# Layer norms 2 to 4 of a transformer kernel turned by halves inside the neighbouring stages, and its low-rank stage reordered

**Profile.** How to read it: one execution, slowest core, us unless ns; L and a number is a source line. 1 busy time by engine, 2 the same in 40 slices (tenths; PEclk the granted TensorE clock), 3 DMA queues, 4 the chain that set the end, 5 groups by cost and what they waited for, 6 DMA issues and landing times.

```text
span 2580.6 us, 39558 instructions
## 1 busy us (share of the span) xinstructions
PE 2457.2 (95%) x13371; PEld 2087.6 (81%) x13371; DVE 1302.9 (50%) x2997; ACT 933.3 (36%) x2495; POOL 732.0 (28%) x434
## 2 busy tenths in 40 slices
PE   5999899999999999977799999999999999998997
PEld 3788788988888888866688888888888888875665
DVE  6444444444444444464544444444444444468775
ACT  2111343444444444440133333333333333326772
POOL 4244423222322223221211221111111121125770
PEclk9999899999999999988899999999999999998998
DMA  3110221111211112101111111111111111100000
GB/s 112 56 43 33 90 74 57 49 65 49 81 49 63 51 49 81 49 25 43 41 35 43 43 43 49 44 43 43 43 43 43 43 43 43 50 9 1 1 1 33
DMA packets 36976, 119.49 MB, mean 46 GB/s; under 512 B 4920, under 2 KB 7352, under 8 KB 36928
## 3 DMA queue, kind: packets, MB, share of 16 engines
q1 hardware_dynamic: 36928, 118.88, 13.3%
HBM read 116.76 MB, written 2.10 MB: 46 GB/s over the span
## 4 chain that ended last, share of the span: by engine, by line
PE 88%; DVE 6%; issue 2%; POOL 2%; ACT 1%; SPq 0%; DMA 0%; POOLq 0%; DVEq 0%; ACTq 0%
PE pj L521 18%; PE pj L522 18%; PE pj L523 18%; PE ou L521 7%; PE ou L523 6%; PE ou L522 6%; PE sc L655 2%; PE sc L757 2%; PE pv L766 2%; PE pv L671 2%; DVE probs L1257 1%; PE tp L872 1%; PE tp L662 1%; PE sc L521 1%; POOL w_lo L393 1%
## 5 line engine op out<-in xcount | busy, mean ns | idle before, releaser
L385 POOL TENSOR_TENSOR w_lo<-raw,w_hi 128x1024 fp32r<-128x1024 f32 x144 | 344.3, 2391 | 1451.7 <-ACT w_hi L968 1451.7
L521 PE MATMUL pj<-xt_hi,w_hi 128*128 128x512 f32 (+2 forms) x1296 | 519.3, 401 | 7.7 <-POOL w_lo L393 2.4
L522 PE MATMUL pj<-xt_lo,w_hi 128*128 128x512 f32 (+2 forms) x1296 | 502.4, 388 | 0.0
L523 PE MATMUL pj<-xt_hi,w_lo 128*128 128x512 f32 (+2 forms) x1296 | 501.7, 387 | 0.0
L521 PEld LDWEIGHTS pj<-xt_hi,w_hi 128*128 128x128 f32 x1296 | 246.6, 190 | 54.4 <-issue 6.2
L521 PE MATMUL ou<-w_hi,act_hi 128*128 128x512 f32 x684 | 275.3, 402 | 12.9 <-DVE act_lo L1495 4.8
L523 PEld LDWEIGHTS pj<-xt_hi,w_lo 128*128 128x128 f32 x1296 | 245.4, 189 | 49.8
L1216 DVE TENSOR_TENSOR x<-x,ou 128x512 f32<-128x512 f32 (+1 forms) x200 | 136.3, 685 | 285.8 <-PE ou L523 285.8
L522 PEld LDWEIGHTS pj<-xt_lo,w_hi 128*128 128x128 f32 x1296 | 246.6, 190 | 42.0
L523 PE MATMUL ou<-w_hi,act_lo 128*128 128x512 f32 x684 | 268.7, 393 | 0.0
L522 PE MATMUL ou<-w_lo,act_hi 128*128 128x512 f32 x684 | 268.1, 392 | 0.0
(11 more groups left out here) (247 smaller groups left out, 4891.6 us busy)
## 6 DMA issues: line engine op xcount, KB each, us to landing
raw<-in_l1a_w SPq DMA_DIRECT2D x80, 512.0 KB, 4.6
raw<-in_l0x_w SPq DMA_DIRECT2D x64, 512.0 KB, 3.9
side<-in_side SPq DMA_DIRECT2D x32, 512.0 KB, 3.8
raw<-in_ffn_w SPq DMA_DIRECT2D x15, 512.0 KB, 3.4
raw<-in_l1x_w SPq DMA_DIRECT2D x7, 512.0 KB, 3.7
raw<-in_l0f_w SPq DMA_DIRECT2D x6, 512.0 KB, 4.0
raw<-in_taylor_w SPq DMA_DIRECT2D x5, 512.0 KB, 6.8
x<-in_x SPq DMA_DIRECT2D x2, 1024.0 KB, 6.6
```

What stands on the lines that cost most here:

```text
L385: pool.tensor_tensor(WL[:, s, :], RAW[:, s, :], f32(WH[:, s, :]), ALU.subtract).then_inc(w_ready[s], 1)
L521: pe.matmul(out, wh, xh, start=first, stop=False)
L522: pe.matmul(out, wh, xl, start=False, stop=False)
L523: return pe.matmul(out, wl, xh, start=False, stop=last)
```

**Timings so far.**

- median of three runs: 2581.75 us
- the profiled execution, its own time: 2582.41 us
- its span in the trace: 2580.6 us
- mean granted TensorE clock: 0.978
- TensorE matmul busy: 2457.2 us (95%)
- VectorE busy: 1302.9 us (50%)
- ScalarE busy: 933.3 us (36%)
- GpSimd busy: 732.0 us (28%)
- chain that ended last, TensorE's share: 88%

**Computes.**

```python
x = x + _L0_attn_ref(_layernorm(x), ...)    # "taylor" and "ffn"
x = x + _L0_xattn_ref(_layernorm(x), ...)   # "l0x": cross-attention, 32 heads
x = x + _L0_ffn_ref(_layernorm(x), ...)     # "l0f": base and low-rank experts
x = x + _L1_attn_ref(_layernorm(x), ...)    # "l1a": decayed attention, 32 heads
x = x + _L1_xattn_ref(_layernorm(x), ...)   # "l1x"
x = x + _L1_ffn_ref(_layernorm(x), ...)     # "l1f"

def _L0_ffn_ref(x, W_org, lora_down, lora_up, lora_keys, Wq):
    base = jnp.einsum('bsi,oi->bso', x, W_org)
    q = jnp.einsum('bi,ki->bk', x.mean(axis=1), Wq)
    scores = jnp.einsum('bk,ek->be', q, lora_keys) / math.sqrt(K)
    coeffs = jax.nn.softmax(scores, axis=-1)
    h = jnp.einsum('bsi,eir->bser', x, lora_down)
    delta = jnp.einsum('be,bser,ero->bso', coeffs, h, lora_up)
    return base + delta * (SCALE * MULTIPLIER)
```

**Change tried.**

- Norms 1, 2 and 3 are done by halves of four batches. Rows are turned into the two score banks (`sc`) instead of the projection banks (`turn_rows`, `rows_hi`, `row_lo`). The first half is turned between the last outputs of the stage before; the second half of norms 1 and 3 follows the second and third projection of the next stage's first half.
- The last half of cross-attention is written out, with norm 2's first half and the base products of batches 0 to 2 in it; the other base products stand between and after the turns of the second half and between the steps of the router. Base products use the projection banks.
- The row sums for the router are taken from each turned bank (`XM`) instead of over all of `xt_hi` and `xt_lo` at the end.
- Low-rank: the four down products of both halves come first (eight groups of `act_hi`/`act_lo` instead of four), then the up products of both halves, with norm 3's first half turned between the last ones.
- Weight slots, their loads and their splits are renumbered to match; in the loops of the stages the order of the work is as before.

```diff
+            def turn_rows(l, batches):
+                for b in batches:
+                    pe.wait_ge(ln_x, B * l + b + 1)
+                    if LT[l] + b >= 2:
+                        pe.wait_ge(lt_done, LT[l] + b - 1)
+                    for c in range(KC):
+                        last = pe.transpose(sc[b % 2][:, c * P:(c + 1) * P], PR[:, 2 + b % 2, c * P:(c + 1) * P], IDN[:])
+                    last.then_inc(lt_full, 1)
...
-            halves(pe, FG, ffn_half)
-            layer_norm(1)
-            pe.wait_ge(c_ready, KC)
+            halves(pe, FG, ffn_half, tail=False)
+            for n in range(HB):
+                ffn_step(None, (FG - 1, 1), "O", n)
+                if n == 1:
+                    turn_rows(1, (0, 1))
+                if n >= 2:
+                    turn_rows(1, (n,))
...
             def l0x_half(now, before):
                 for kind, n in L0X_STEPS:
+                    l0x_step(now, before, kind, n)
+                    if not before and kind == "F" and n in (1, 2):
+                        turn_rows(1, (2 * n + 2, 2 * n + 3))
...
-            halves(pe, HG, l0x_half)
-            layer_norm(2)
+            halves(pe, HG, l0x_half, tail=False)
...
+            def base(b):
+                n, bank = nth(PJ["l0f"], 0, 0, b)
...
+                pe.wait_ge(lt_done, LT[2] + b + 1)
+                pj_free(n)
+                for c in range(KC):
+                    last = mm3(pj[bank][:], rows(XT, b)(c), wrows(BASE_SLOTS)(c), c == 0, c == KC - 1)
+                last.then_inc(pj_full, 1)
...
+            l0x_tail("T", 0)
+            l0x_tail("V", 0)
+            l0x_tail("T", 1)
+            pe.wait_ge(sc_done, HG * B + 2)
+            turn_rows(2, (0, 1))
+            l0x_tail("O", 0)
+            l0x_tail("V", 1)
+            l0x_tail("T", 2)
+            base(0)
+            l0x_tail("O", 1)
+            l0x_tail("V", 2)
+            l0x_tail("T", 3)
+            turn_rows(2, (2,))
+            base(1)
+            l0x_tail("O", 2)
+            l0x_tail("V", 3)
+            turn_rows(2, (3,))
+            base(2)
+            l0x_tail("O", 3)
+            base(3)
+            turn_rows(2, (4, 5))
+            base(4)
+            turn_rows(2, (6, 7))
+            base(5)
+            pe.wait_ge(lt_done, LT[2] + B)
             for c in range(KC):
-                last = pe.matmul(sc[0][:, 0:B], LQ[:, c, :], XM3[:, c, :], start=c == 0, stop=c == KC - 1)
+                last = pe.matmul(sc[0][:, 0:B], LQ[:, c, :], XM[:, c, :], start=c == 0, stop=c == KC - 1)
             last.then_inc(lf_pe, 1)
+            base(6)
             pe.wait_ge(lf_v, 1)
             pe.matmul(sc[1][0:B, 0:E], LQT[:], KEYS[:], start=True, stop=True).then_inc(lf_pe, 1)
+            base(7)
             pe.wait_ge(lf_v, 5)
             pe.transpose(sc[0][0:E, 0:B], LCO[:], IDN[0:B, 0:B]).then_inc(lf_pe, 1)
+            down(0, 0)
             pe.wait_ge(lf_v, 6)
...
+            for e in range(1, KC):
+                down(0, e)
+            for e in range(KC):
+                down(1, e)
+            for b in range(HB):
+                up(0, b)
+            pe.wait_ge(lf_v, 7)
+            up(1, 0)
+            up(1, 1)
+            turn_rows(3, (0, 1))
+            up(1, 2)
+            turn_rows(3, (2, 3))
+            up(1, 3)
...
             def l1a_half(now, before):
                 for kind, n in L1A_STEPS:
                     l1a_step(now, before, kind, n)
+                    if not before and kind == "F" and n in (1, 2):
+                        turn_rows(3, (2 * n + 2, 2 * n + 3))
...
# VectorE, from the last outputs of cross-attention on
-            for dst, t in ((XM, XTH), (XM2, XTL)):
-                dve.tensor_reduce(dst[:].rearrange("p c b -> p (c b)"),
-                                  f32(t[:]).rearrange("p c (b s) -> p (c b) s", b=B), axis=AX.X, op=ALU.add).then_inc(lf_sum, 1)
...
+            def row_lo(l, b):
...
+                last = dve.tensor_tensor(XTL[at], turned, f32(XTH[at]), ALU.subtract)
+                if l == 2:
+                    last = dve.tensor_reduce(XM[:, :, b], turned, axis=AX.X, op=ALU.add)
+                last.then_inc(lt_done, 1)
...
+            l0x_tail("V", 2)
+            row_lo(2, 2)
+            add_base(1)
+            l0x_tail("O", 2)
+            l0x_tail("V", 3)
+            row_lo(2, 3)
+            add_base(2)
+            l0x_tail("O", 3)
+            half_deviation(2, 1)
+            add_base(3)
+            half_rstd(2, 1)
+            row(2, 4)
+            row(2, 5)
+            row_lo(2, 4)
+            row(2, 6)
+            row_lo(2, 5)
+            row(2, 7)
+            add_base(4)
+            row_lo(2, 6)
+            row_lo(2, 7)
+            add_base(5)
```

More of the change, by code:

```diff
@@ L186, in build @@
         KEYS = sb("lora_keys", [P, E])
+        with ExitStack() as shared:
+            QI = shared.enter_context(nc.sbuf_tensor("q3_int", [P, 4, 64, 3], I32))
         LQ = sb("lora_wq", [P, KC, P])
@@ L339, in _, with load_l0x, load_sides @@
                 load(s, SLOT["ffn"][s], a["ffn_w"][0, s])
+            def load_l0x(i, n):
+                s = L0X_SLOTS[n]
+                src = a["l0x_w"][i, n] if isinstance(i, int) else a["l0x_w"][bass.ds(i, 1), n].rearrange("a p n -> (a p) n")
+                load(s, i + SLOT["l0x"][s], src)
+            def load_sides(i):
+                for hf in range(2):
+                    sp.wait_ge(sx_nm, i * B + (hf + 1) * HB)
+                    src = a["side"][i, hf] if isinstance(i, int) else a["side"][bass.ds(i, 1), hf].rearrange("a p n -> (a p) n")
+                    sp.dma_start(FS[:, hf].rearrange("p b h s -> p (b h s)"), src).then_inc(fs_in[hf], 16)
             sp.wait_ge(ta_lo, 2 * TAYLOR)
@@ L348, in _ @@
             sp.wait_ge(c_ready, KC)
-            with sp.Fori(0, HG) as i:
[L350 to L361, removed]
+            load(2, SLOT["l0f"][2], a["l0f_w"][0])
+            with sp.Fori(0, HG - 1) as i:
+                load_l0x(i, 2)
+                load_l0x(i, 3)
+                load_sides(i)
+                load_l0x(i + 1, 0)
+                load_l0x(i + 1, 1)
+            load_l0x(HG - 1, 2)
+            load_l0x(HG - 1, 3)
+            load_sides(HG - 1)
+            for n in range(1, 5):
+                load(L0F_SLOTS[n], SLOT["l0f"][L0F_SLOTS[n]], a["l0f_w"][n])
+            load(2, SLOT["l0f_up"], a["l0f_w"][NSLOT])
+            with sp.Fori(0, HG) as i:
+                for n, s in enumerate(L1A_SLOTS):
+                    load(s, i + SLOT["l1a"][s], a["l1a_w"][bass.ds(i, 1), n].rearrange("a p n -> (a p) n"))
                 sp.wait_ge(sc_done, i * B + 2 + SC["l1a"])
                 sp.dma_start(DT[:], a["decay"][bass.ds(i, 1)].rearrange("a p n -> (a p) n")).then_inc(dt_in, 16)
-            for s in (1, 2, 3, 0, 4):
-                load(s, SLOT["l1x"][s], a["l1x_w"][s])
+            for n, s in enumerate((3, 4, 0, 1, 2)):
+                load(s, SLOT["l1x"][s], a["l1x_w"][n])
             for n, s in enumerate(WO_SLOTS):
@@ L606, in ffn_half @@
                 for kind, n in FFN_STEPS:
[L607 to L624, removed]
@@ L626, in _, with ffn_step @@
-            halves(pe, FG, ffn_half)
-            layer_norm(1)
-            pe.wait_ge(c_ready, KC)
+                    ffn_step(now, before, kind, n)
+            def ffn_step(now, before, kind, n):
+                if kind == "F" and now:
+                    i, hf = now
+                    s, j = n % 2, n // 2
+                    if hf == 0 and j == 0:
+                        ready(s, i + SLOT["ffn"][s])
+                    project(nth(PJ["ffn"], i, 8, hf * 4 + n), wcols(s, j), wide(XT, hf))
+                if kind == "O" and before:
+                    i, hf = before
+                    m, bank = nth(OU["ffn"], i, B, hf * HB + n)
+                    if n == 0:
+                        if hf == 0:
+                            ready(2, i + SLOT["ffn"][2])
+                        pe.wait_ge(ff_lo, i * 4 + (2 * hf + 2))
+                    ou_free(m)
+                    for j in range(2):
+                        last = mm3(ou[bank][:], both(A, lambda t: grp(t, 2 * hf + j)[:, n * S:(n + 1) * S]),
+                                   wcols(2, 0, 512, 512)(j), j == 0, j == 1)
+                    last.then_inc(ou_full, 1)
@@ L635, in l0x_half, with l0x_step @@
+            def l0x_step(now, before, kind, n):
+                if now if kind in "FS" else before:
+                    if kind in "FS":
                         i, hf = now
-                    elif kind in "TVO" and before:
+                    else:
                         i, hf = before
                         t = i * B + (hf * HB + n)
-                    else:
-                        continue
                     if kind == "F" and n < 4:
-                        s, x = ((0, XT), (1, C))[n // 2]
+                        s, x = ((3, XT), (4, C))[n // 2]
+                        if not before and n == 2:
```

(198 more changed lines are left out.)

205 lines of the change are left out of this document (103 added, 102 removed).

**Outcome.** The edit saved 2.2% of the run time.

The changed kernel takes 2523.86 us (median of four runs, 2520.97 to 2526.01) against 2581.59 us: the ratio is 0.9775, 95% interval 0.9758 to 0.9792, so 58 us faster. The profiled execution took 2521.75 us, with a span of 2520.0 us. The forecast was 2535 us.

What follows compares the result with a forecast made beforehand. TensorE was taken to bound the kernel, busy 2457.2 of 2580.6 us. Gains of 8 (norm 1), 11 (tail and norm 2), 18 (low-rank) and 10 (norm 3) sum to 47 us, giving 2535 us, range 2518 to 2556.

Steps and rivals of the forecast that it cites:

- the prize: Between-stage norms and low-rank stage: about 53 us idle plus 25 us lost to the clock, at most about 78 us winnable.
- Norm 1: Norm 1, rows turned between last outputs and behind two projections: idle falls to about 4, clock loss to 2; 8 us won.
- Cross-attention tail and norm 2: Three base products fill the tail, one covers the second half's statistics after the last output: 19 falls to 8, 11 won.
- Low-rank stage: Full sums of x go, other half covers up-product waits, base product covers 2.7 of router's 6.75: 27 to 9, 18 won.
- Norm 3: Its 6.48 us wait shrinks behind two up products, but first projections share VectorE: 19 falls to 9, 10 us won.
- Norm steps between outputs could delay the output that TensorE wants: Rival, 1128 to 1290 us: short waits hold the clock at half, 124 us busy becomes 206; ends near 2615 (slower: 0.03).

**Why the time fell by 58 us where 47 were forecast.**

The change turns the rows of layer norms 1 to 3 between other work of TensorE, fills the cross-attention tail and the router with base products, and lets both halves' down products precede the up products. The main cause of the gain is what was forecast: matmuls now stand where TensorE idled behind VectorE's serial chains, and the lower clock that went with the idling went too. Between the last scores of cross-attention and the first of the next attention idle time fell from 42.8 to 6.8 us, and the clock rose from 0.83 to 0.97 of full speed; that stretch is 56.6 us shorter (174.6 to 117.9). With the four interleavings in it undone at once (norm 2, the router, the order of the low-rank halves, norm 3) the kernel took 2560.77 us, 35.6 us more than the changed one by the ratios to the kernel before, and 33.2 us of it lay in the stretch. Of the other 23.4 us of the stretch the traces put 12.6 down to GpSimd's splits and clearing, which no longer hold VectorE, and 5.9 to two long row sums of VectorE; 4.9 us were not isolated.

Point by point:

- **TensorE bounds the kernel, and the prize is idle time plus lost clock, about 78 us.** Right, but for where some of it came from (see the router and norm 3). The same 552 matmuls ran in both kernels, and 36.0 us of idle time and 19 us of lost clock went from the stretch alone.
- **Norm 1: 8 us.** Right in size, as far as it can be told: 7.3 us in the profile of the changed kernel (10.2 us won by the first scores, 2.9 given back in the half behind them), but 3.3 to 7.4 us in the profiles of five variants that share this code. No run undid norm 1 alone.
- **Cross-attention tail and norm 2: 11 us.** The forecast took 19 us there to fall to 8, since the second half's statistics still follow the last output. 9.8 were left (6.8 idle, 3 of clock), so about 9 were won. The size is close, but partly by luck: behind the last output TensorE idled only 3.0 us. The rest, 3.8 us and the clock lost behind it, stands in the tail ahead of the first base product. With norm 2 whole and all base products behind it the kernel was 14.5 us slower (12.8 us in the stretch), and a part of that is eight row sums of about 0.6 us each, which then lengthen the norm.
- **Low-rank stage: 18 us, with 9 left open.** This step was mis-sized by 9 us. Nothing was left open: TensorE has no wait from norm 2's end to the next attention, and its clock is at 1.00. The two waits ahead of the up products (2.17 and 2.67 us) were covered as forecast: with the first half's up products put back ahead of the second half's down products the kernel was 9.0 us slower (8.8 us in the stretch). The router is what was misread. The forecast read the 6.75 us wait in the router as the router's serial chain, of which one base product could cover 2.7. The wait was one 8x8 scaling on VectorE that lasted 5.73 us while GpSimd split weights and cleared a buffer. With nothing changed in the kernel before but GpSimd held until the router's end, the scaling took 0.22 us, the wait 1.24 us, and the kernel was 5.4 us faster. The chain that is left is short: with nothing beside the router in the changed kernel, and GpSimd held until its end, the kernel was 5.7 us slower (3.9 us in the stretch), and TensorE's waits in it were 0.26, 1.25 and 0.25 us. Two base products and a down product cover that. In the changed kernel GpSimd is idle through the router (1162.27 to 1170.26 us), as it waits for ScalarE's part of a split.
- **Norm 3: 10 us, with 9 left open, since the first projections would share VectorE with the second half.** Mis-sized by 9 us as well. Nothing was left open, and sharing VectorE cost no wait. A third of the gap was GpSimd's by the traces: from the last up product to the first projection 12.7 us with norm 3 whole in the changed kernel, against 19.5 before. In the changed kernel GpSimd's splits wait for the norm's rows; before, they ran beside them, and VectorE needed 6.68 us for three rows instead of 1.5. That this is the cause was not shown by a run of its own. Undoing the interleaving alone cost 8.5 us (10.2 us in the stretch).
- **Norm steps between outputs could delay the output that TensorE wants, and such waits hold the clock down from 1128 to 1290 us (2615 us).** The delay did occur once: norm 2's square root and its table load (1.48 us on ScalarE) stand ahead of a copy in the tail, and TensorE's wait there grew from 2.28 to 3.80 us, with the clock at its lower level behind it (four matmuls in 1.19 us instead of 0.60). It did not spread: from 1143 us on the clock was at 1.00, its upper level of 2.4 GHz. The sum itself does not come out. 206 for 124 us of busy time, less 43 of idle time, give 2621 us and not 2615; and the 124 us count the five from 1245 to 1250 us twice. The window from 1128 to 1290 us has 119.16 us at 0.82.
- **Not foreseen: a loss in the loop.** The change cleared a buffer on GpSimd during the last turns of cross-attention. VectorE's 128x2 scaling then lasted 5.76 us instead of 2.31, TensorE waited 2.26 us where it had not waited before, and the half took 2.5 us more. A kernel with the clearing moved again was not tried.

So the mechanism was right, and the size was 11 us short: 9 us more than forecast in the low-rank stage and 9 more around norm 3, less 2 in the tail with norm 2 and some 4 in norm 1 and the loops. In both steps that missed, a long wait on VectorE was read as VectorE's own work alone. The traces put 12.6 us of the gaps in these two stages down to GpSimd holding it, where the forecast had left 18 us open.

**What to carry to other kernels.**

Where a wait ends on a tiny operation, look at that operation's own length before calling the wait a chain: 5.73 us for 8x8 elements was another engine's doing here. When a serial chain is interleaved, also keep GpSimd off VectorE while it runs: of the 56.6 us in this stretch about 12 came from that, and one added wait gave 5.4 us of them in the kernel before. Look too at what else stands in the order of an engine that gets a new step: a square root with its table load cost TensorE 1.5 us of waiting. Once a gap is filled, count the clock too: here it gave back 19 us beside 36 us of idle time.

**What the runs showed of the hardware.**

- VectorE's tensor_scalar operations on on-chip memory (no operand in the matmul banks) were held while GpSimd ran: 5.73 us instead of 0.22 for 8x8, 5.76 instead of 0.17 for 128x2, 6.68 instead of 1.5 for three rows of 128x512. The hold went on across two GpSimd operations that followed each other closely (a split and a clearing); behind each of the splits in norm 3, though, VectorE got one row in, and TensorE turned it (1263.89 and 1265.92 us). In such windows an 8x1 tensor_scalar (0.14 us at 1193.48 us), a reciprocal (0.20 us), bn_stats (0.69 us) and tensor_tensor adds with one operand in the matmul banks (0.69 us) kept their length. The Trainium skill, "SBUF — State Buffer", section "Who interferes with whom", states that VectorE and GpSimd share one pair of ports as an exclusive lock, taken by tensor_scalar in its two-port modes and not by an instruction with at most one input there outside them; these traces agree with it.
- A tensor_tensor with both inputs in on-chip memory was held as well: the low part of the first down product, with GpSimd splitting weights until 1176.98 us, took 2.76 us.

```profile
1174.77 2.76 DVE L1736 TENSOR_TENSOR act_lo<-side,act_hi 128x512 fp32r<-128x512 f32 x1 [0.70 <-ACT act_hi L1210]
```

- The clock fell behind a single wait: 3.8 us ahead of 1127.69 us in the changed kernel, after which four 128x128 matmuls took 1.19 us instead of 0.60, that is the lower level of 1.2 GHz. Waits of 1.45 and 1.55 us around 1153 us left the next wide matmul at 0.50 us, near full speed. In between the same wait went both ways: behind 2.28 us at that place of the tail the four matmuls took 0.68 us in the kernel before and 1.19 us with norm 2 whole.
- The same code with the same wait of about 2.3 us, the half of cross-attention ahead of the tail, ran at a clock of 1.00 in the profile of the changed kernel and of 0.94 in that with all four interleavings undone (26.91 and 28.52 us busy).
